# Layer norm sums computed a stage ahead, and three graph stages rewritten as software pipelines

## The chip, the cores and the metric

One core of a Trainium2 chip runs the whole program. The metric is the device time of one execution in microseconds (us). PE is TensorE, DVE is VectorE, ACT is ScalarE, POOL is GpSimd, SP is SyncE, which here only issues DMAs.

## The reference, cut to what matters

The input x is 16 batches of 512 rows of 128 numbers, float32. Eight layers follow each other, each as x = x + layer(layernorm(x)). The first layer (two graph aggregations and an LSTM) and the second (a mixture of experts), and the eigenvectors U of the graph Laplacian, are not touched by the change. The others are these:

```python
# spectral filter (L1 gnn)
agg = einsum('mn,bnd->bmd', U.T, f); h = relu(agg @ W1 + b1); out = einsum('nm,bmd->bnd', U, h @ W2 + b2)
# slice attention (L1 ffn): per batch row softmax weights, 8 heads of 64 slices, attention among the slices
# graph attention (L2 gnn)
Wh = f @ W; s1 = Wh @ a1; s2 = Wh @ a2
e = leaky_relu(s1[:, :, None] + s2[:, None, :], 0.2); e = where(adj == 0, -inf, e)
out = softmax(e, -1) @ Wh
# routed experts (L2 ffn): one of 32 small experts per row
# diffusion (L3 gnn), 8 Euler steps, x0 = f, h = f @ fc_in_w.T + fc_in_b
h = h + dt * (alph * 0.5 * (adj @ h - h) + h @ w_eff - h + x0)
# mixture (L3 ffn): shared expert and the best 2 of 4 experts
```

The layer norm is (x - mean) / sqrt(var + 1e-5) over the 128 numbers of a row.

## The kernel before, in words

X, all of x, stays in SBUF as 64 tiles of 128 rows (`TILES`), four tiles (`TQ`) to a batch, 16 batches (`B`). Each layer is a stage, a function that writes one instruction stream for each engine (`nc` blocks). The streams are ordered by semaphores alone (`wait_ge`, `then_inc`), in the order written out by hand, and all engines meet between two stages. All matmuls of the stages below are float32 except where `BF` stands. `P8` is the eight PSUM banks, each 128 x 512 float32.

- `back_transform` (L2362) turns the eigenvectors of the tridiagonal matrix into those of the graph. SP loads X back from DRAM at L2395. DVE scales U (L2484), copies a product (L2487), and walks through seven doublings (L2495 to L2506), in each of which it waits for PE twice.
- `Normalised` (L2569) is the layer norm of the spectral, graph attention and diffusion stages. It works one batch ahead: DVE computes mean, differences, squares, their sum and the variance of batch b+1 in the middle of batch b, ACT takes the root (`root`, L2621), DVE waits for it and writes the normalised rows. PE waits at L2612 until the rows of the batch before have been added to X, so no two batches are under way at once.
- `gnn_spectral` (L2669): for each batch, in a hardware loop (`Fori`), PE aggregates with U (L2695, four matmuls of 512 columns), ACT copies, PE multiplies by W1 (L2698), ACT applies relu, PE multiplies by W2 and adds b2 by a matmul of one row (L2702, L2703, four pairs), ACT copies, PE multiplies by UT (L2708, 16 matmuls of 128 columns), DVE adds to X (L2742). Each step waits for the one before.
- `RowNorms` (L2754) is the layer norm of slice attention and of the routed experts, and `Mixture` (L1213) has the same thing: at the start of the stage DVE sums all 8,192 rows (`means`, L2769, L1278), ACT squares tile after tile with a running sum (`squares`, L2781, L1465) and takes the root (L2784, L1468), DVE forms the scale and shift, and ACT then normalises each batch (`rows`, L2799, L1474).
- `slice_attention` (L2804) and `routed_experts` (L3273) are pipelines already, written out without loops; the second alternates between `units` of a batch and an eighth of the experts.
- `graph_attention` (L3148): for each batch PE transposes the rows, multiplies by W (L3186) and by the two vectors (L3189, L3190), ACT copies (L3211 to L3213), DVE forms e in passes over 128 x 2048 elements: scores (L3245, four parts), leaky relu (L3247), mask (L3233), row maximum (L3250). ACT takes exp with row sums (L3217), PE transposes the weights (L3195, 16 tiles, a bank per group of four), ACT copies each bank (L3223), PE multiplies by Wh (L3201, 16 matmuls), DVE divides and adds to X. One batch at a time.
- `diffusion` (L3492): M holds the step matrix. For each batch PE transposes the rows and multiplies by fcT (L3532), DVE writes the state hT (L3595) and x0 (L3596). In each of 8 steps PE transposes hT (L3537) and multiplies it by w2 (L3539), ACT copies the transposed state (L3560), PE multiplies by M (L3542, four matmuls), DVE adds x0 (L3602). In the first step the root of the next batch stands in ACT's stream ahead of the copy.
- `mixture` (L2639) runs `Mixture` as the last stage, `store` writes X out.

One matmul of 512 columns in float32 is recorded as two instructions, one of 128 columns as two, a transpose as one.

Of the kernel before, what the change touches and what calls it, by code (L numbers as in the profile page):

```python
# [12 lines left out]
N = 512  # L13
# [1199 lines left out]
class Mixture:  # L1213
# [5 lines left out]
    def __init__(self, nc, C, G, sb, sem, W, hidden, E, dims, beside, work=None, xn=None):  # L1219
# [13 lines left out]
        if hidden:  # L1233
# [6 lines left out]
            sb(n, [128, TILES]) for n in ("nmean", "ssq", "var", "sd", "rs", "nmr", "tmp"))  # L1240
        self.eps = sb("eps", [128, 1])
# [35 lines left out]
    def means(self, v):  # L1277
        v.tensor_reduce(self.nmean[:, :], self.G.X[:, :, :], AX.X, ALU.add)  # L1278
        v.memset(self.eps[:, :], LN_EPS)
        v.drain()  # L1280
        v.tensor_scalar(self.nmean[:, :], self.nmean[:, :], -1.0 / D, None, ALU.mult)
        v.drain().then_inc(self.mean_ready, 1)
# [176 lines left out]
    def scalar(self, act):  # L1459
        P8, X, E = self.C.psum, self.X, self.E  # L1460
        act.wait_ge(self.mean_ready, 1)
        for t in range(TILES):
# [899 lines left out]
def back_transform(nc, C, G):  # L2362


    with ExitStack() as ctx:
# [22 lines left out]
        ut_turned, ut_copied = sem("ut_turned"), sem("ut_copied")  # L2388
        uu_ready, uu_copied, step_ready, stepped = sem("uu_ready"), sem("uu_copied"), sem("step_ready"), sem("stepped")
# [88 lines left out]

        @block.vector
        def _(v):  # L2480
# [4 lines left out]
            d().then_inc(scaled, 1)  # L2485
            v.wait_ge(gram_ready, 1)
# [82 lines left out]
class Normalised:  # L2569
# [3 lines left out]
    def __init__(self, nc, C, G, sb, sem, bank=7, turn=True):  # L2573
        self.C, self.G, self.bank, self.turn = C, G, bank, turn
        self.xn = sb("xn", [128, TQ, D])
        self.xt = sb("xt", [128, TOK]) if turn else None
        self.sq = sb("ln_sq", [128, TQ, D])
        self.mean, self.var, self.sd, self.rs, self.tmp = (
            sb(n, [128, TQ]) for n in ("ln_mean", "ln_var", "ln_sd", "ln_rs", "ln_tmp"))
        self.var_ready, self.sd_ready = sem("ln_var_ready"), sem("ln_sd_ready")  # L2580
        self.added = sem("added")
        self.xn_ready, self.xt_turned, self.xt_ready = sem("xn_ready"), sem("xt_turned"), sem("xt_ready")

    def rows(self, b):
        return self.G.X[:, bass.ds(b * TQ, TQ), :]

    def vector(self, v, b):
        x = self.rows(b)
        wide = [128, TQ, D]
        v.tensor_reduce(self.mean[:, :], x, AX.X, ALU.add)  # L2590
        v.drain()
        v.tensor_scalar(self.mean[:, :], self.mean[:, :], 1.0 / D, None, ALU.mult)
        v.drain()
        v.tensor_tensor(self.xn[:, :, :], x, self.mean[:, :].unsqueeze(2).broadcast_to(wide), ALU.subtract)
        v.drain()
        v.tensor_tensor(self.sq[:, :, :], self.xn[:, :, :], self.xn[:, :, :], ALU.mult)
        v.drain()
        v.tensor_reduce(self.tmp[:, :], self.sq[:, :, :], AX.X, ALU.add)
        v.drain()
        v.tensor_scalar(self.var[:, :], self.tmp[:, :], 1.0 / D, LN_EPS, ALU.mult, ALU.add)  # L2600
        v.drain().then_inc(self.var_ready, 1)
        v.wait_ge(self.sd_ready, b + 1)
# [3 lines left out]
        v.tensor_tensor(self.xn[:, :, :], self.xn[:, :, :], self.rs[:, :].unsqueeze(2).broadcast_to(wide), ALU.mult)  # L2606
        v.drain().then_inc(self.xn_ready, 1)
# [1121 lines left out]
```

## Time and profile before

| | us |
|---|---|
| median of 3 runs (12768.63 to 12771.18) | 12770.2 |
| the profiled execution, as timed | 12774.61 |
| its span, first to last instruction | 12772.8 |
| PE busy | 7571.0 (59%) |
| DVE busy | 7779.6 (61%) |
| ACT busy | 3423.6 (27%) |
| mean granted clock of PE | 0.638 |

The page also shows the span in 40 slices of 319 us. These are three of its lines:

```
PE   6776777766655795910444444201357854787779
DVE  6666666665666888886888888778643544322211
PEclk5555555555555897955555555555677876899978
```

Each digit is a tenth of full use in that slice. PEclk is the clock that PE was granted, where 5 is half speed (1.2 GHz) and 9 is nearly full speed (2.4 GHz). The last eleven digits are the seven stages from `back_transform` to `mixture`. The figures before them belong to stages that are not touched.

### The profile page before, as it was taken

The numbers are of one execution on the slowest core, as the hardware profiler recorded it, in microseconds if no ns is written. First come the engines' busy times: TensorE is split into PE (matmuls) and PEld (weight loads), VectorE is DVE, ScalarE is ACT, GpSimd is POOL, SyncE is SP. The second block draws the span as 40 slices with busy tenths as digits, with TensorE's granted clock in tenths as the row PEclk, the third lists the DMA queues.
The fourth block names the chain that finished last, engine by engine and source line by source line (L and its number), as shares of the span: only waits on it lengthen the run. The fifth ranks groups of instructions, "written<-read, shape, count | busy, mean of one in ns | idle before, by whom it ended". The sixth has DMA issues, their size and how long they took to land. (4 is left out here: it accounts for less than half of the span.)

```text
span 12772.8 us, 137965 instructions
## 1 busy us (share of the span) xinstructions
PE 7571.0 (59%) x28050; PEld 5080.5 (40%) x28056; DVE 7779.6 (61%) x33515; ACT 3423.6 (27%) x11308; POOL 514.6 (4%) x757
## 2 busy tenths in 40 slices
PE   6776777766655795910444444201357854787779
PEld 5666666666555563300222222101235433333332
DVE  6666666665666888886888888778643544322211
ACT  2222222232222554600333333100002323410033
POOL 0000000000000342300000000000000000000000
PEclk5555555555555897955555555555677876899978
DMA  0000000000000000000000000000000000000000
GB/s 20 1 1 0 1 0 0 1 1 1 1 1 1 15 1 1 0 0 15 1 1 1 1 1 1 1 0 0 0 14 3 1 4 0 4 4 0 0 3 13
DMA packets 38271, 35.49 MB, mean 3 GB/s; under 512 B 10138, under 2 KB 29928, under 8 KB 37355
## 3 DMA queue, kind: packets, MB, share of 16 engines
q1 hardware_dynamic: 37616, 29.02, 0.8%
q14 instruction: 521, 4.27, 0.1%
q8 instruction: 134, 2.20, 0.1%
HBM read 20.53 MB, written 8.48 MB: 2 GB/s over the span
## 5 line engine op out<-in xcount | busy, mean ns | idle before, releaser
L754 PE MATMUL banks<-st_sgn,st_add 128*128 128x384 bf16 x768 | 367.4, 478 | 1087.8 <-ACT st_sgn L792 1087.8
L268 PE MATMUL banks<-tri_pair_p,ones 128*128 128x1 f32 x1022 | 299.5, 362 | 1199.3 <-DVEq L434 1146.9
L792 ACT ACTIVATE st_sgn<-st_ring 128x384 bf16<-128x384 f32 x768 | 401.3, 523 | 1468.7 <-DVEq L948 1468.7
L415 DVE CUSTOM_DVE_ANT_0 tri_work<-banks,tri_row 128x512 f32<-128x512 f32 (+3 forms) x1279 | 654.3, 553 | 217.2 <-PE banks L211 141.6
L268 PEld LDWEIGHTS banks<-tri_pair_p,ones 128*128 128x128 f32 x1022 | 256.0, 311 | 1281.1 <-DVEq L434 1198.8
L241 PE MATMUL banks<-ident,tri_cur_hot 128*128 128x128 f32 x2558 | 722.5, 449 | 0.0
L2168 PE MATMUL banks<-ident,ZR 128*128 128x128 f32 x96 | 21.6, 418 | 1148.7 <-PEq L1195 671.9
L910 DVE SCALAR_TENSOR_TENSOR st_w<-st_x,st_d,st_ring 128x192 f32<-128x192 f32 (+1 forms) x1278 | 534.7, 418 | 179.8 <-issue 121.0
L754 PEld LDWEIGHTS banks<-st_sgn,st_add 128*128 128x128 bf16 x768 | 80.3, 105 | 1367.0 <-issue 1367.0
L241 PEld LDWEIGHTS banks<-ident,tri_cur_hot 128*128 128x128 f32 x2558 | 606.1, 333 | 0.0
L262 PEld LDWEIGHTS banks<-tri_ZU,tri_cur_hot 128*128 128x128 f32 x2398 | 568.9, 333 | 0.0
L262 PE MATMUL banks<-tri_ZU,tri_cur_hot 128*128 128x12 f32 (+14 forms) x2398 | 523.5, 350 | 0.0
L3542 PE MATMUL banks<-l3g_M,l3g_h 128*128 128x512 f32 x1024 | 494.6, 628 | 34.8 <-ACT l3g_h L3560 34.8
L3602 DVE TENSOR_TENSOR l3g_hT<-banks,l3g_x 128x512 f32<-128x512 f32 x128 | 88.5, 692 | 642.5 <-PE banks L3542 642.5
L931 DVE SCALAR_TENSOR_TENSOR st_ring<-st_ring,st_e,st_w 128x192 f32<-128x192 f32 x1026 | 429.0, 418 | 80.5 <-issue 4.6
L2168 PEld LDWEIGHTS banks<-ident,ZR 128*128 128x128 f32 x96 | 19.6, 226 | 1149.4 <-issue 1149.4
L327 ACT COPY tri_ZU<-tri_Z 128x4 f32<-128x4 f32 (+3 forms) x511 | 99.8, 195 | 1331.1 <-DVEq L468 1331.1
L319 ACT ACTIVATE tri_sc<-tri_ZU,tri_f 128x4 f32<-128x4 f32 (+3 forms) x511 | 151.8, 297 | 1069.1 <-DVEq L425 924.1
L1704 PE MATMUL banks<-leaf_h,UT 128*128 128x128 f32 (+3 forms) x1280 | 389.7, 420 | 25.1 <-POOLq L1798 24.4
L731 PE MATMUL banks<-st_same,st_add 128*128 128x192 bf16 x1536 | 402.1, 364 | 1.1 <-ACT st_same L795 1.1
L312 ACT COPY tri_row<-banks 128x256 f32<-128x256 f32 (+1 forms) x895 | 278.2, 311 | 382.6 <-PE banks L241 375.5
L795 ACT ACTIVATE st_same<-banks 128x384 bf16<-128x384 f32 x768 | 362.7, 472 | 5.0 <-PE banks L758 5.0
(1023 smaller groups left out, 19817.6 us busy)
## 6 DMA issues: line engine op xcount, KB each, us to landing
x<-X SPq DMA_DIRECT2D x1, 4096.0 KB, 15.9
out<-X SPq DMA_DIRECT2D x1, 4096.0 KB, 15.9
tri_adj_rows<-in_adj SPq DMA_DIRECT2D x1, 1024.0 KB, 5.5
tri_adj_cols<-in_adjT SPq DMA_DIRECT2D x1, 1024.0 KB, 7.7
U<-in_adjT SPq DMA_DIRECT2D x1, 1024.0 KB
UT<-in_l0g_WihT SPq DMA_DIRECT2D x1, 1024.0 KB
ZTP<-in_l0g_WhhT SPq DMA_DIRECT2D x1, 1024.0 KB
l2g_mask<-in_adj SPq DMA_DIRECT2D x1, 1024.0 KB, 5.1
```

Source lines behind the costliest of these rows:

```text
L241: last = pe.matmul(P8[:, bank, b * 128:(b + 1) * 128], wide(b), C.ident[:, :], start=True, stop=True)
L262: pe.matmul(P8[:, 6, 0:2 + 2 * j], wide(b), ZU[:, b, 0:2 + 2 * j], start=(b == ph), stop=(b == 3))
L268: pe.matmul(P_sum, C.ones[:, :], pair_p[:, :], start=True, stop=True).then_inc(p_summed, 1)
L415: v.tensor_tensor_reduce(work[:, b, c:N], PA[:, b, c:N], row[:, c:N], 1.0, 0.0, ALU.mult, ALU.add, q4[:, b:b + 1])
L731: pe.matmul(counts[:, s, 0:W], add[:, kind, :], same[:, (t - 1) // 2 % 4, (t - 1) % 2, :], start=False, stop=False, skip_group_check=True)
L754: pe.matmul(sums(c), add[:, EACH, :], flat(sgn[:, c % 8, :, :]), start=True, stop=False, skip_group_check=True)
L792: act.activation(sgn[:, c % 8, :, :], ring[:, r:r + 2, :], ACT.Sign).then_inc(signed, 1)
L795: act.activation(flat(same[:, (c - 1) % 4, :, :]), sums(c - 1), ACT.Abs).then_inc(same_made, 1)
L910: stt(w[lanes, :], x[lanes, slot, :, :].rearrange("p c j -> p (c j)"), dm[lanes, t:t + 1], p1[lanes, :], ALU.subtract, ALU.mult)
L931: stt(row(t)[lanes, :], p2[lanes, :], em[lanes, t:t + 1], w[lanes, :], ALU.mult, ALU.add)
L1704: last = pe.matmul(o, self.wih[:, p - 1, g * D:(g + 1) * D], self.h[s][:, k:nw * p:p], start=True, stop=(k == 0))
L3542: last = pe.matmul(P8[:, 4, :], h[:, m, :], M[:, m, :], start=False, stop=(m == 3))
```

## The change

- Row sums move. A new class `RowSums` sums the rows of one batch on DVE (`means`) and on ACT (`squares`), into one of two pairs of buffers that outlive the stages. Every stage calls it for the stage that follows, batch by batch, after it has added to X. `back_transform` does so for the spectral stage, on an ACT that had no stream there. Each stage is left with the root, the scale and shift and the normalising. `Normalised` is gone.
- The spectral filter becomes a pipeline without loops, in which PE works on four batches in turn with double buffers. b2 is loaded 128 times and added by DVE instead of by a matmul.
- Graph attention becomes a pipeline. W has a 129th column, W a1, so that s1 comes with Wh; DVE's four first passes add mask, s1 and s2 at once, so the separate mask pass is gone. The division and the addition to X are one instruction per tile.
- Diffusion takes two batches side by side, in turns, step by step, without loops.

The diff, cut to its core:

```diff
@@ back_transform
+        @block.scalar
+            act.wait_ge(x_loaded, 16)
+            for b in range(B):
+                sums.squares(act, b)
...
             d().then_inc(scaled, 1)
+            v.wait_ge(x_loaded, 16)
+            sums.means(v, 0)
+            sums.means(v, 1)
             v.wait_ge(gram_ready, 1)
             v.tensor_copy(VT[:, :, :], P8[:, 0:4, :])
...
                 d().then_inc(factor_ready, 1)
+                sums.means(v, 2 + 2 * s)
                 v.wait_ge(x_ready, s + 1)
...
                 d().then_inc(x_copied, 1)
+                sums.means(v, 3 + 2 * s)
@@ RowSums
+    def means(self, v, b):
+        t = slice(b * TQ, (b + 1) * TQ)
+        v.tensor_reduce(self.nmean[:, t], self.G.X[:, t, :], AX.X, ALU.add)
+        v.drain()
+        v.tensor_scalar(self.nmean[:, t], self.nmean[:, t], -1.0 / D, None, ALU.mult)
+        v.drain().then_inc(self.mean_ready, 1)
+    def squares(self, act, b):
+        act.wait_ge(self.mean_ready, b + 1)
+        if b:
+            act.drain()
+        for q in range(TQ):
+            t = b * TQ + q
+            act.activation(self.junk[:, q, :], self.G.X[:, t, :], ACT.Square, bias=self.nmean[:, t:t + 1],
+                           accum_out=self.ssq[:, t:t + 1])
@@ slice_attention
                     ln.rows(act, i + 4, xn[(i + 4) % 5]).then_inc(xn_ready, 1)
+                if was:
+                    ln.next.squares(act, i - 1)
                 if on:
                     act.wait_ge(att_turned, i + 1)
...
                     d().then_inc(added, 1)
+                    ln.next.means(v, i - 1)
@@ routed_experts
+                if c == 5 and b >= 2:
+                    ln.next.squares(act, b - 2)
+            ln.next.squares(act, B - 2)
             summed_out(B - 1)
+            ln.next.squares(act, B - 1)
...
                 v.drain().then_inc(added, 1)
+                ln.next.means(v, b)
```

The new orders of the engines. In the spectral stage, PE (each line with its waits):

```python
for i in range(B + 3):   # if the batch exists
    agg(i)               # waits xn_ready(i), agg_copied(i-2)
    lin1(i - 1)          # waits agg_copied(i-1), h_ready(i-3)
    lin2(i - 2)          # waits h_ready(i-2), o_ready(i-4)
    y(i - 3)             # waits o_ready(i-3), added(i-5)
```

ACT in the same turn copies agg(i), applies relu to i-1, normalises i+2 and squares i-4. DVE adds b2 to i-2, adds i-3 to X and sums its rows.

In graph attention, for i from -3 to 15, each item only where its batch exists:

```python
# PE
transposes of att(i), 4 groups   # wait att_ready(i); group 3 waits for ACT's copy of group 0
Wh and s1, s2 of i + 2           # wait xt_ready(i+2), wh_copied(i+1), e_ready(i+1)
transposes of xn(i + 3)          # wait xn_ready(i+3), xt_ready(i+2)
y(i)                             # waits for all four copies of i, added(i-1)
# ACT
4 copies of att(i) transposed; 2 copies of Wh(i + 2) (waits lin_ready), drain; exp(i + 1) (waits e_ready);
copy of xt(i + 3); rows(i + 4); squares(i - 1)
# DVE
e(i + 2) (waits wh_copied(i+2), att_ready(i)); then 1/sum, X update and means of i (waits y_ready(i))
```

In diffusion, for i from 0 to 7 (pairs), n from 0 to 7 (steps), s in 0, 1:

```python
# PE
wait state_ready[s]; turn(s); w2 matmul; if n == 4: inputs(i + 1, s); wait h_copied[s]; 4 matmuls by M
# after the steps: for s in 0, 1: wait state_ready[s]; turn(s)
# inputs: wait xn_ready; 4 transposes; wait xt_ready; matmul by fcT
# ACT
wait turned[s]; copy h[s]; if n == 2: rows of the next pair; if n == 4: copy xt; if n == 6: squares of the last pair
# DVE
for s in 0, 1: wait h0_ready[s]; hT[s]; x0[s]   (start of the pair)
for n, s: wait stepped[s]; hT[s] = P8 + x0[s]
for s in 0, 1: wait turned[s]; X += P8; means
```

## Rows read from the trace of the kernel before

**Rows 1.** Windows by stage: busy us (instructions) of PE, PEld, DVE, ACT, POOL; clock; DMA.
```profile
9532.50:9831.10 298.60, 241.73 (x928) 165.92 (x928) 85.04 (x208) 31.49 (x64) 0.00 (x0) 0.80 0.00 0
10386.90:10893.90 507.00, 224.98 (x1122) 188.56 (x1122) 239.76 (x370) 153.87 (x304) 0.00 (x0) 0.61 0.01 2
10893.90:11298.10 404.20, 349.43 (x1008) 152.45 (x1008) 124.21 (x168) 168.79 (x386) 2.31 (x3) 0.88 0.01 3
11298.10:12236.50 938.40, 729.76 (x1956) 306.32 (x1956) 199.14 (x385) 90.72 (x163) 0.00 (x0) 0.93 0.00 1
12236.50:12772.80 536.30, 459.42 (x1056) 159.00 (x1056) 85.93 (x131) 221.72 (x500) 0.14 (x1) 0.78 0.03 10
10990.00:11290.00 300.00, 300.00 (x792) 109.40 (x789) 94.81 (x140) 101.87 (x156) 0.00 (x0) 1.00 0.00 0
12340.00:12740.00 400.00, 400.00 (x818) 113.03 (x817) 62.79 (x92) 149.29 (x254) 0.00 (x0) 0.86 0.00 0
```

**Rows 2.** Timeline of the spectral stage: start us, duration us, engine, line, operation [idle before].
```profile
9538.51 6.48 PE L2695 MATMUL banks<-U,l1g_xn 128*128 128x512 f32 x8 [10.13 <-DVEq L2748]
9631.53 3.70 PE L2695 MATMUL banks<-U,l1g_xn 128*128 128x512 f32 x8 [0.98 <-DVEq L2744]
```

**Rows 3.** Timeline of the graph attention stage: its first exp, a middle batch, the last.
```profile
10419.07 0.72 ACT L3217 ACTIVATE l2g_att<-l2g_e,l2g_nm 128x512 f32<-128x512 f32 x1 [7.77 <-DVEq L3253]
10632.99 0.72 ACT L3217 ACTIVATE l2g_att<-l2g_e,l2g_nm 128x512 f32<-128x512 f32 x1 [7.76 <-DVEq L3253]
10635.99 3.67 PE L3195 MATMUL banks<-ident,l2g_att 128*128 128x128 f32 x16 [13.31 <-ACTq L3218]
10640.34 3.84 PE L3201 MATMUL banks<-l2g_wh,l2g_attT 128*128 128x128 f32 x32 [0.68 <-ACT l2g_attT L3223]
10647.53 2.07 PE L3186 MATMUL banks<-l2g_w,l2g_xt 128*128 128x128 f32 x8 [0.68 <-ACT l2g_xt L2626]
10650.97 2.05 PE L3190 MATMUL banks<-l2g_xt,l2g_wa 128*128 128x512 f32 x2
10869.39 2.29 DVE L3247 SCALAR_TENSOR_TENSOR l2g_e<-l2g_e 128x2048 f32<-128x2048 f32 x1
```

**Rows 4.** Timeline of the diffusion stage: first step of a batch, and a later one.
```profile
11614.66 5.40 PE L3542 MATMUL banks<-l3g_M,l3g_h 128*128 128x512 f32 x8 [3.02 <-ACT l3g_h L3560]
11620.87 0.66 PE L3537 MATMUL banks<-ident,l3g_hT 128*128 128x128 f32 x4 [0.81 <-DVEq L3603]
11622.23 3.68 PE L3542 MATMUL banks<-l3g_M,l3g_h 128*128 128x512 f32 x8
11626.72 0.66 PE L3537 MATMUL banks<-ident,l3g_hT 128*128 128x128 f32 x4 [0.81 <-DVEq L3603]
```

**Rows 5.** Timeline where slice attention, routed experts and the last mixture begin.
```profile
9856.56 1.86 SPq L2868 DMA_DIRECT2D l1f_blog<-l1f_blog_parts  x3
9867.66 1.65 ACT L2799 ACTIVATE l1f_xn<-X,l1f_nmr,l1f_rs 128x128 f32<-128x128 f32 x4
10924.82 1.28 ACT L2784 ACT_TABLE_LOAD   x1
10928.68 3.19 ACT L2799 ACTIVATE l2f_xn<-X,l2f_nmr,l2f_rs 128x128 f32<-128x128 f32 x8 [2.22 <-DVEq L2794]
12243.74 0.43 SPq L1265 DMA_DIRECT2D l3f_w<-in_l3f_sw  x1
12274.69 3.19 ACT L1474 ACTIVATE l3f_xn<-X,l3f_nmr,l3f_rs 128x128 f32<-128x128 f32 x8 [2.67 <-DVEq L1291]
```

**Rows 6.** Groups of instructions: count | busy us, mean ns | idle before: the row squares.
```profile
L2781 ACT ACTIVATE l2f_xn<-X,l2f_nmean 128x128 f32<-128x128 f32 x64 | 24.7, 388 | 15.2 <-DVEq L2772 14.8
```

**Rows 7.** DMA issues: count, KB each, us to landing: the reload of X.
```profile
X<-x SPq DMA_DIRECT2D x1, 0.5 KB, 17.0
```

**Rows 8.** Timeline of the back transformation: X's load issued, the doublings' first pass.
```profile
9359.33 0.78 SPq L2395 DMA_DIRECT2D X<-x  x1
9374.33 0.69 DVE L2496 TENSOR_TENSOR back_SU<-back_S,back_down 128x512 f32<-128x512 f32 x1 [2.30 <-POOLq L2421]
```

More of the change, by code:

```diff
@@ L1213, with __init__ @@
 class Mixture:
-    def __init__(self, nc, C, G, sb, sem, W, hidden, E, dims, beside, work=None, xn=None):
+    def __init__(self, nc, C, G, sb, sem, W, hidden, E, dims, beside, work=None, xn=None, sums=None):
         self.C, self.G, self.W, self.hidden, self.E, self.dims, self.beside = C, G, W, hidden, E, dims, beside
@@ L1461, in scalar @@
         act.wait_ge(self.mean_ready, 1)
-        for t in range(TILES):
+        for t in range(0 if self.sums else TILES):
             if t and t % 8 == 0:
@@ L2712, in _ @@
         @block.scalar
         def _(act):
+            ln.roots(act)
             act.wait_ge(loaded, 64)
[L2716 to L2725 removed]
@@ L2727, in _ @@
-            ln.root(act, 0)
-            with act.Fori(0, B - 1) as b:
-                batch(b, True)
-            batch(B - 1, False)
+            act.wait_ge(ln.norms_ready, 1)
+            for b in range(2):
+                ln.rows(act, b, xn[b]).then_inc(xn_ready, 1)
+            for i in range(B + 3):
+                if i < B:
+                    act.wait_ge(agg_ready, i + 1)
+                    if i >= 2:
+                        act.wait_ge(lin1_ready, i - 1)
+                    act.copy(agg[i % 2][:, :], P8[:, i % 2, :]).then_inc(agg_copied, 1)
+                if 1 <= i <= B:
+                    b = i - 1
+                    act.wait_ge(lin1_ready, b + 1)
+                    if b >= 2:
+                        act.wait_ge(lin2_ready, b - 1)
+                    act.activation(h[b % 2][:, :], P8[:, 2 + b % 2, :], ACT.Relu, bias=b1[:, :]).then_inc(h_ready, 1)
+                if i + 2 < B:
+                    ln.rows(act, i + 2, xn[i % 2]).then_inc(xn_ready, 1)
+                if i >= 4:
+                    ln.next.squares(act, i - 4)
@@ L3440, in tt @@
                 v.drain()
-            ln.means(v)
+            ln.first(v)
             v.wait_ge(masks_made, 1)
@@ L3478, in add_back @@
                 v.drain().then_inc(added, 1)
+                ln.next.means(v, b)
             for u in range(U):
@@ new lines, in inputs, with turn @@
+            def inputs(i, s):
+                pe.wait_ge(xn_ready[s], i + 1)
+                for q in range(TQ):
+                    last = pe.transpose(P8[:, 4 * s, cols(q)], xn[s][:, cols(q)], C.ident[:, :])
+                last.then_inc(xt_turned[s], 1)
+                pe.wait_ge(xt_ready[s], i + 1)
+                pe.matmul(P8[:, 4 * s + 1, :], fcT[:, :], xt[s][:, :], start=True, stop=True).then_inc(h0_ready[s], 1)
+            def turn(s):
+                for q in range(TQ):
+                    last = pe.transpose(P8[:, 4 * s + 2, cols(q)], hT[s][:, cols(q)], C.ident[:, :])
+                last.then_inc(turned[s], 1)
```

606 lines of the change are left out of this document (308 added, 298 removed).

## The prediction

> **What bounds the kernel now.** I read the page first (which slices of the span the touched stages fill, and which engine is busy there), then busy time by stage, then the timeline of one batch in each rewritten stage, last the openings of the stages. The stages of the change fill the last 3,413 of 12,773 us; the rest is untouched. The table by stage [rows 1] shows that none of the three rewritten stages keeps an engine full: spectral has PE busy 242 of 299 us, at a granted clock of 0.80 of full; graph attention 225 of 507, at 0.61; diffusion 730 of 938, at 0.93. The reason is order: one batch at a time passes from engine to engine. In the two windows with full pipelines PE is busy all the time ([rows 1], its last two lines). In the timelines the reader is to look at the wait in brackets: PE waits 13.31 us for exp in graph attention [rows 3], 0.81 us for DVE in every diffusion step and 3.02 us in each batch's first step [rows 4]. The openings show the other loss: ACT begins to normalise 35 to 38 us after slice attention, routed experts and mixture begin, behind row sums of all of X [rows 5, 6].
>
> **Prices.** A float32 matmul of 512 columns takes PE (3.70 - 0.28)/4 = 0.86 us at the full clock, 0.28 being the end of the last one behind its issue [rows 2]; one of 128 columns (3.84 - 0.28)/16 = 0.22 [rows 3]. At the half clock these double: 2.05 with its end for one of 512 columns [rows 3]. One DVE pass over 128 x 512 takes 0.69 us [rows 8], 0.77 with its drain; over 128 x 2048 2.29 [rows 3]. Sums of one batch by the new class: DVE 0.77 + 0.25 = 1.02 us, ACT four squares at 0.39 [rows 6] and a drain, 1.75 us. Rows of one batch: 3.19/8 x 4 = 1.6 us on ACT [rows 5].
>
> **Spectral.** A batch needs 3.42 + 0.86 + 4 x 0.22 + 16 x 0.22 = 8.7 us of PE; the four one-row matmuls for b2 are gone. ACT has two copies (1.2), rows (1.6) and squares (1.75) in that time, DVE 2.6 us, and each result is asked for a whole turn after it is made. So PE sets the pace: 16 x 8.74 = 140 us. The first aggregation starts as before, 6 us into the stage, at the half clock (6.48 instead of 3.70 [rows 2]), +3. Behind the last matmul come DVE's addition, means and ACT's squares, and the meeting of the engines: 5 us. Together 154 against 298.6 [rows 1]: **-145**. If the clock fell as in the last window of [rows 1], to 0.86 with PE busy throughout, the 140 would be 163.
>
> **Graph attention.** DVE per batch: e in four parts (2.6, from 0.69 each), two passes of 2.29, a negation: 7.5 us; then 2.3 us for the X update and means, hidden behind a wait. ACT: four copies 2.1, Wh 0.85, exp 3.0 (from its start at 10632.99 to PE's at 10635.99 [rows 3]), xt 0.5, rows 1.6, squares 1.75: 9.8 us. PE: 2.0 + 1.8 + 0.5 + 3.6 = 7.9 us at the full clock. No engine has more than 10, but two rings of waits are longer. The one: e(k) done, PE's Wh and s (1.8 + 0.27), ACT's copies (0.85), e(k+1) (7.5): 10.6 us. The other goes through ACT's order: Wh copies 0.85, exp 3.0, xt 0.5, rows 1.6, squares 1.75, first copy of the turned weights 0.6, PE's fourth group of transposes 0.5, Wh and s 2.1, handovers 0.3: **11.2 us**. In it PE waits some 3 us ahead of the fourth group, and [rows 4] show what follows a wait of 3.02 us: the M matmuls take 5.40 instead of 3.68, at 1.2 GHz. With the fourth group and Wh at that clock (0.9 and 3.9, from 3.67 for four groups and 2.07, 2.05 [rows 3]) the ring is 13.3 us. I take 13.3; the ends are 11.2 and 15 (PE at the half clock throughout: 15.8 us of work). The first exp began 32 us into the stage [rows 1, 3]; without the mask pass and with the norms ready at once I take 27.5. After the last e there are exp, transposes, y, update, sums and the meeting: 18. So 27.5 + 15 x 13.3 + 18 = 245 against 507: **-262** (-294 to -236).
>
> **Diffusion.** PE's step for a batch: transposes and w2 from 11620.87 to 11622.23, 1.36, and M 3.42 [rows 4]: 4.78 us, where the step now takes 5.85 (11620.87 to 11626.72). With two batches in turns, the other batch's 4.78 us cover DVE's 1.1; ACT's copy lies beside w2 as now. 128 x 4.78 = 612. The rest: 16 last turns 8; 14 inputs at n = 4, where PE waits for ACT's copy with nothing else queued, 0.5 + 0.86 + 0.9 = 2.3 each, 32; seven changes of pair. There DVE does hT, X and two sums, X and two sums, hT and x0 in a row, some 6.1 us behind PE's last matmul, while PE has 1.0 us of turns: 5.1 us idle, and after it the half clock (5.40 against 3.68, 1.7 lost): 7 x 6.8 = 48. The work ahead of the first step (weights, M, norms, two inputs at the half clock) I estimate at 28, the end at 7. Sum 735 against 938.4: **-203** (-185 to -223: the change of pair may cost 4 to 9, the inputs 1.4 to 3 each). Rows and squares in ACT's stream (1.75 at most) lie within 4.78 - 0.6 of idle; only if that is gone would they delay a copy.
>
> **Openings.** Mixture: first rows at 12274.69; then only the weights are waited for, the last of them issued at 12243.74 [rows 5], landed by about 12246.5: **-28**. Routed experts: first rows at 10928.68, 34.8 us into the stage [rows 1, 5]; left are loads, casts and scales, near 9.5 us: **-25**. Slice attention: its folding and its bias hold DVE until 9856.56, where SP sends the parts on; scales 2.4 and ACT's copies 2.8 follow, so the rows start near 9861.8 instead of 9867.66 [rows 5]: **-6**. Two of these stages then pay at their end for the next stage's sums, 1.0 + 1.9: **+6** in all. Within their pipelines I cost the sums at nothing: in routed experts PE is full and DVE and ACT are a third busy [rows 1], in the window from 10990; in slice attention both have waits longer than 1.75 us each turn. If that cover were gone, 16 turns of up to 1.75 us would cost 28 each.
>
> **Back transformation.** This gets worse. X's load is issued at 9359.33 [rows 8] and lands 17.0 us later [rows 7], 9376.3. DVE now stops for it ahead of its copy of VT. It then sums two batches (2.0) and does the 4.4 us of copies; the first doubling starts at 9382.8 instead of 9374.33 [rows 8]: **+8.5** (5 to 12). The other 14 sums fit in waits for PE.
>
> **Sum.** -145 - 262 - 203 - 28 - 25 - 6 + 6 + 8.5 = -654.5. The profiled execution took 12774.6 us, so 12120; it stands 4.4 above the median, so **12116**.
>
> **Rivals.** (a) PE's clock holds in graph attention: the ring is 11.2 us, 12084. For it: PE is 70% busy there; against it: the 3.02 us of [rows 4] were enough. (b) The clock does not hold in full stages: 0.86 with PE never idle is what the last window of [rows 1] shows, against 1.00 in the one before it. That window has matmuls with few rows or 64 columns; the new streams have none, which speaks against. Spectral +23, diffusion's 652 us of PE at 0.86 +106: 12245. (c) ACT changes its function table twice a batch where squares now stand between exps, in slice and graph attention. A load is 1.28 us [rows 5]: 2 x 1.28 x 32 = 82, 12198. Against it: in routed experts 64 squares ran after graph attention's exp, and the one load stands behind them, ahead of the root. The Trainium skill, "ScalarE: Activation LUTs", section on table sets, lets cheap functions sit in every set but does not name square among its examples, and prices a switch at about 2.66 us with its drain; by that it would be +170. The rows decide against a switch. (d) The pairs do not overlap in diffusion, since the streams are in order and a late copy of one batch holds the other: the pace stays 5.85 and 128 x 1.07 = 137 are not won: 12253. (e) The other side: the three stages lose their loops, and instructions must be delivered once for each batch. They have 2,128 + 2,918 + 4,460 = 9,506 recorded instructions [rows 1]; if delivery held them up by over 654.5/9,506 = 0.069 us each, the kernel would be slower than before; at 0.1 us it would be 12116 + 951 = 13067. Against it: routed experts and mixture are written out already, and PE is never idle in their windows. The Trainium skill, "Runtime: NRT & Kernel Launch", section on instruction fetch, even has taken branches as the dearer thing; no row here prices that.
>
> **Chances.** My forecast 0.60 (its own range 12075 to 12165), (a) 0.17, (b) 0.10, (c) 0.03, (d) 0.04, (e) 0.03, and 0.03 for sizes wrong in ways I do not see. The range 12045 to 12230 holds the forecast, (a) and (c) and leaves (b), (d) and (e) outside. A measurement of this kernel can tell 0.2%, 26 us, from no change. Faster 0.97: all but (e). Of (e)'s 0.03 I give 0.01 to a delay that just eats the gain, 0.02 to slower.
>
> **What would show it.** Right: spectral near 154 us with PE full; diffusion steps 4.8 us apart with gaps of 5 us after every 16; graph attention's exps 13 us apart with PE waiting for ACT ahead of the fourth group; no table load between exp and square; the first doubling 8 us later. Wrong: a graph ring under 11 or over 15 us, a granted clock under 0.9 in diffusion, "issue" waits in the new streams, or slice attention longer per turn than before.

## The result, and the profile after

The changed kernel takes 12085.0 us (median, 12074.9 to 12090.3) where the kernel before takes 12770.7: ratio 0.9461, 95% interval 0.9449 to 0.9474. The prediction's 12116 was 31 us too high and its range held the time. The ring of graph attention (a ring is a closed chain of waits, once around which is one period) was shorter than forecast. Its opening, and the mixture, differed from the forecast too. The total lies at rival (a)'s 12084, but not for rival (a)'s reason, as the part on the prediction shows.

The profiled execution has a span of 12088.0 us (12772.8 before). Busy time of the seven stages that the change touches, in the order of [rows 1], with the mixture's window here up to the end of the span; columns are window, length, busy time of PE, its weight loads, DVE, ACT and POOL, granted clock, DMA share, GB/s:

```profile
9358.60:9544.70 186.10, 121.20 (x392) 75.42 (x392) 66.29 (x86) 26.38 (x128) 12.19 (x44) 0.77 0.08 23
9544.70:9697.40 152.70, 141.84 (x800) 102.58 (x800) 37.55 (x72) 71.64 (x225) 0.00 (x0) 0.97 0.01 2
9697.40:10249.10 551.70, 429.75 (x1636) 237.66 (x1636) 293.68 (x369) 202.35 (x461) 1.74 (x5) 0.86 0.01 2
10249.10:10472.50 223.40, 153.33 (x994) 132.64 (x994) 157.36 (x235) 152.12 (x436) 0.03 (x1) 0.81 0.02 6
10472.50:10855.80 383.30, 350.04 (x1008) 152.66 (x1008) 128.80 (x196) 169.40 (x387) 2.28 (x3) 0.91 0.01 3
10855.80:11590.60 734.80, 665.08 (x1956) 311.53 (x1956) 139.03 (x233) 138.71 (x340) 0.00 (x0) 0.96 0.01 2
11590.60:12088.00 497.40, 449.19 (x1056) 156.47 (x1056) 77.10 (x129) 196.36 (x372) 0.14 (x1) 0.82 0.04 10
```

Graph attention keeps PE busy for 69% of its time (44% in [rows 1]), spectral 93%, diffusion 91%. Two things are gone: time in which PE stood, and half clock while it worked. In diffusion, with the same 1,956 instructions, PE's standing time fell from 208.7 to 69.8 us and its busy time from 729.8 to 665.1, as the granted clock rose from 0.93 to 0.96. In spectral the two fell from 56.9 to 10.9 and from 241.7 to 141.8. There 38.7 us of PE's busy time before were the one-row matmuls for b2, so b2's move to DVE has a part in the 145.9 us, and no run here separates it from the pipeline. Against the prediction (a stage runs from SP's first load of it to SP's first load of the next):

| stage | before | after | change | predicted |
|---|---|---|---|---|
| back transformation | 173.2 | 186.1 | +12.9 | +8.5 |
| spectral | 298.6 | 152.7 | -145.9 | -145 |
| slice attention | 555.8 | 551.7 | -4.1 | -6 and 3 at its end |
| graph attention | 507.0 | 223.4 | -283.6 | -262 |
| routed experts | 404.2 | 383.3 | -20.9 | -25 and 3 at its end |
| diffusion | 938.4 | 734.8 | -203.6 | -203 |
| mixture and store | 536.3 | 497.4 | -38.9 | -28 |

**Spectral.** A turn of the pipeline in the timeline (start, duration, engine, line, operation; in brackets the idle time before it), to be read beside [rows 2]:

```profile
9600.24 3.60 PE L2717 MATMUL banks<-U,l1g_xn 128*128 128x512 f32 x8
...
9603.67 1.02 PE L2724 MATMUL banks<-l1g_agg,l1g_w 128*128 128x512 f32 x2
...
9604.53 1.05 PE L2731 MATMUL banks<-l1g_w,l1g_h 128*128 128x128 f32 x8
...
9605.42 3.74 PE L2740 MATMUL banks<-l1g_o,UT 128*128 128x128 f32 x32
...
9609.00 1.45 PE L2717 MATMUL banks<-U,l1g_xn 128*128 128x512 f32 x3
```

No PE row has a bracket: PE waits for nothing, and the next aggregation starts 8.76 us after this one (predicted 8.74).

**Graph attention.** PE's rows over two batches:

```profile
10351.56 4.16 PE L3215 MATMUL banks<-l2g_wh,l2g_attT 128*128 128x128 f32 x32
10355.56 1.47 PE L3189 MATMUL banks<-ident,l2g_att 128*128 128x128 f32 x12
10359.12 1.03 PE L3189 MATMUL banks<-ident,l2g_att 128*128 128x128 f32 x4 [2.09 <-ACT l2g_attT L3230]
10359.94 1.93 PE L3198 MATMUL banks<-l2g_w,l2g_xt 128*128 128x129 f32 x8
10361.66 1.53 PE L3199 MATMUL banks<-l2g_xt,l2g_wa 128*128 128x512 f32 x2
10363.02 0.60 PE L3207 MATMUL banks<-ident,l2g_xn 128*128 128x128 f32 x4
10363.46 3.74 PE L3215 MATMUL banks<-l2g_wh,l2g_attT 128*128 128x128 f32 x32
10367.04 1.48 PE L3189 MATMUL banks<-ident,l2g_att 128*128 128x128 f32 x12
10371.40 0.66 PE L3189 MATMUL banks<-ident,l2g_att 128*128 128x128 f32 x4 [2.88 <-ACT l2g_attT L3230]
10371.89 1.06 PE L3198 MATMUL banks<-l2g_w,l2g_xt 128*128 128x129 f32 x8
10372.78 1.02 PE L3199 MATMUL banks<-l2g_xt,l2g_wa 128*128 128x512 f32 x2
```

The wait is where the prediction put it, ahead of the fourth group of transposes, for ACT's first copy. But only the first of the two is followed by the half clock (Wh 1.93 and s2 1.53 instead of 1.06 and 1.02). The periods, from exponential to exponential, vary with it. Apart from the first and the last they are 10.6 us where neither Wh nor s2 runs at the half clock, 11.5 to 11.9 where s2 and at most the end of Wh do, and 12.1 to 12.8 where both do. From the first exponential at 10281.88 to the last batch's first one at 10451.97 are 15 periods, 11.34 us in the mean: the ring without clock loss is 11.2 in the prediction, with it in every batch 13.3. The other half of the ring is ACT's wait, in its chain of waits from 10290 to 10430:

```profile
ACT l2g_wh L3235 <- PE banks L3199: 27.4, 12, 3.7
ACT l2g_attT L3230 <- PE banks L3189: 0.7, 3, 0.2
```

ACT stands for 2.3 us per batch until PE's s2 matmul, L3199, is done, though it copies only the Wh results ahead of that.

The stage's opening, up to the first exponential, takes 32.8 us; before the change it was 32.1, and the prediction had 27.5. The rows show why:

```profile
10276.05 2.06 PE L3198 MATMUL banks<-l2g_w,l2g_xt 128*128 128x129 f32 x8 [8.18 <-DVEq L3282]
10277.90 1.92 PE L3199 MATMUL banks<-l2g_xt,l2g_wa 128*128 128x512 f32 x2
...
10279.85 0.65 ACT L3235 COPY l2g_wh<-banks 128x258 f32<-128x258 f32 x2 [9.51 <-PE banks L3199]
...
10281.88 0.72 ACT L3241 ACTIVATE l2g_att<-l2g_e,l2g_nm 128x512 f32<-128x512 f32 x1
```

The first batch's scores are ready when PE starts the second batch's Wh, at 10276.05. ACT's order puts the copy of that Wh, and a table load of 1.28 us, ahead of the exponential.

**Diffusion.** Steps of one batch are 4.81 us apart (10935.31 to 10940.12 to 10944.93, the w2 matmuls), where they were 5.85 [rows 4]. A change of pair:

```profile
10963.95 0.69 DVE L3662 TENSOR_TENSOR l3g_hT<-banks,l3g_x 128x512 f32<-128x512 f32 x1 [4.12 <-PE banks L3586]
...
10964.76 0.69 DVE L3629 TENSOR_TENSOR X<-X,banks 128x512 f32<-128x512 f32 x1
10965.62 0.69 DVE L2595 TENSOR_REDUCE row_mean<-X 128x4 f32<-128x512 f32 x1 [0.17 <-issue]
...
10966.67 0.69 DVE L3629 TENSOR_TENSOR X<-X,banks 128x512 f32<-128x512 f32 x1
10967.53 0.69 DVE L2595 TENSOR_REDUCE row_mean<-X 128x4 f32<-128x512 f32 x1 [0.17 <-issue]
...
10968.59 0.75 DVE L3655 TENSOR_SCALAR l3g_hT<-banks,l3g_fcb 128x512 f32<-128x512 f32 x1
...
10969.76 1.12 PE L3569 MATMUL banks<-ident,l3g_hT 128*128 128x128 f32 x4 [4.38 <-DVEq L3657]
...
10970.67 1.92 PE L3581 MATMUL banks<-l3g_hT,l3g_w 128*128 128x512 f32 x2
```

DVE adds and sums two old batches before it starts a new one; PE waits 4.38 us and then runs at 1.2 GHz (1.92 for w2, 1.02 in a full step).

**Back transformation.** DVE's first sum, to be read beside [rows 7, 8]:

```profile
9375.68 0.69 DVE L2595 TENSOR_REDUCE row_mean<-X 128x4 f32<-128x512 f32 x1 [12.53 <-DMA X<-x]
...
9382.17 0.69 DVE L2510 TENSOR_TENSOR back_SU<-back_S,back_down 128x512 f32<-128x512 f32 x1
```

DVE stands for 12.53 us until X has landed. The first doubling starts 23.5 us after the load's issue instead of 15.0: the 8.5 of the prediction. The other 4.4 us are in the update of U behind it.

**Function tables.** ACT's table loads from 9355 on, by line, with count, busy time and mean ns:

```profile
L2630 ACT ACT_TABLE_LOAD x3 | 3.8, 1283 | 5.0 <-PEq L57 5.0
L3034 ACT ACT_TABLE_LOAD x1 | 1.3, 1283 | 0.0
L3241 ACT ACT_TABLE_LOAD x1 | 1.3, 1283 | 0.1
L3595 ACT ACT_TABLE_LOAD x1 | 1.3, 1283 | 1.8 <-PEq L57 1.8
L1511 ACT ACT_TABLE_LOAD x1 | 1.3, 1283 | 0.0
```

Seven in all, at roots (L2630), exps and the sigmoid, and none at a Square, L2606: rival (c) is out. The kernel before had 37, nearly all from graph attention's turns between root and exp. First rows are normalised 9.2 us into the mixture and 10.5 into routed experts, where it was 38.1 and 34.7.

### The profile page after: what moved, and what is told of

Read it like the earlier page. It is cut to its first block and busy times, and to the rows that moved or that the text cites. A ratio compares the mean times of both kernels' runs of the same rounds, so it can differ in the third digit from the quotient of the medians.

```text
span 12088.0 us, 135374 instructions
## 1 busy us (share of the span) xinstructions
PE 7331.7 (61%) x27794; PEld 4966.7 (41%) x27800; DVE 7600.1 (63%) x33178; ACT 3511.0 (29%) x11777; POOL 514.9 (4%) x757
```

## The experiments

Each starts from the changed kernel, except e2. A median of one run set is worth some 10 us (the changed kernel's own runs lie within 15.5, and the kernel before, timed beside each set, had medians of 12766.1 to 12775.5), so the stage lengths of the profiled execution decide. Their scatter can be read from stages that an experiment leaves alone: graph attention was 223.4, 217.0, 215.7, 219.3 and 215.8 us (mean 218.2), diffusion 734.4 to 738.9 (mean 736.0), the back transformation 183.3 to 186.1, the mixture without the store 474.4 to 497.1. The differences below are to these means, for the back transformation and the spectral stage to the changed kernel's own 186.1 and 152.7.

| run | median us | ratio, 95% interval | back | spectral | slice | graph | routed | diffusion | mixture |
|---|---|---|---|---|---|---|---|---|---|
| before | 12770.7 | 1 | 173.2 | 298.6 | 555.8 | 507.0 | 404.2 | 938.4 | 519.5 |
| after | 12085.0 | 0.9461, 0.9449-0.9474 | 186.1 | 152.7 | 551.6 | 223.4 | 383.3 | 734.8 | 480.7 |
| e1 | 12167.7 | 0.9528, 0.9512-0.9544 | 173.3 | 182.1 | 556.3 | 234.1 | 406.6 | 729.5 | 525.7 |
| e2 | 12751.2 | 0.9974, 0.9960-0.9988 | 173.2 | 298.1 | 556.2 | 510.4 | 407.5 | 925.1 | 515.0 |
| e3 | 12113.1 | 0.9484, 0.9468-0.9500 | 186.1 | 152.8 | 551.6 | 244.4 | 385.6 | 738.9 | 497.1 |
| e4 | 12242.4 | 0.9584, 0.9568-0.9600 | 183.4 | 154.2 | 552.8 | 217.0 | 387.2 | 898.8 | 484.4 |
| e5 | 12044.6 | 0.9425, 0.9412-0.9438 | 186.1 | 152.7 | 551.6 | 215.7 | 383.8 | 700.4 | 490.9 |
| e6 | 12071.9 | 0.9448, 0.9435-0.9461 | 183.4 | 154.1 | 553.0 | 219.3 | 383.8 | 726.9 | 486.3 |
| e7 | 12081.0 | 0.9457, 0.9444-0.9469 | 186.1 | 154.6 | 553.2 | 219.5 | 383.6 | 735.0 | 490.5 |
| e8 | 12071.4 | 0.9450, 0.9438-0.9463 | 173.2 | 154.1 | 552.7 | 215.8 | 383.9 | 735.1 | 480.7 |
| e9 | 12073.0 | 0.9460, 0.9446-0.9475 | 183.3 | 154.2 | 552.9 | 202.5 | 383.8 | 734.4 | 481.0 |
| e10 | 12067.9 | 0.9450, 0.9436-0.9465 | 186.1 | 152.7 | 551.6 | 205.8 | 383.8 | 737.9 | 484.2 |
| e11 | 12006.5 | 0.9404, 0.9392-0.9417 | 173.3 | 154.1 | 552.8 | 205.9 | 383.6 | 686.8 | 474.4 |
| e12 | 12007.3 | 0.9398, 0.9385-0.9411 | 173.2 | 154.0 | 552.9 | 202.4 | 383.6 | 685.6 | 491.0 |

**e1, each stage sums for itself.**

```diff
-        self.next = RowSums(C, G, sb, sem, at + 1)
+        self.own = RowSums(C, G, sb, sem, at)
+        self.next = NoSums()
```

`first` takes the means of `own` in two halves, `roots` its 64 squares, as the kernel before did; `NoSums` does nothing. The mixture sums for itself as well.

> The changed kernel, but each stage takes its row sums again at its own start, and the back transformation takes none. Theory (the sums on the stage's front were on the path, and handing them on costs only what shares the back transformation): back transformation 13 us shorter than in the changed kernel, spectral stage +27, slice +3, graph attention +24 for the opening and up to -11 for the ring that loses its squares, routed +22, diffusion +12, mixture +29: about +93 in all, 12178 us. Rival (the sums were hidden, and the stages got shorter by their pipelines alone): less than +20, under 12105 us. Rival for the graph attention ring (DVE or the clock sets the period, not ACT's squares): period stays at 11.3 us.

Measured +83 us, not +93. Five of the stages came near what was expected: back -13, spectral +29, slice +5, graph +16, routed +23. The mixture was +40 for +29: PE stands for 60.1 us in it instead of 31.5, which is the 29, and the rest is the clock (0.78 granted). Diffusion was 6 us shorter, not 12 longer. From its first to its last w2 matmul it took 670.9 us instead of 694.8, and the opening ahead of that was 49.8 us instead of 27.1. So in diffusion the handed-on sums save 23 us at the start, and cost 24 in the steps and 4 at the end. PE's waits for DVE at the pair changes show where (this run, then the changed kernel):

```profile
PE banks L3580 <- DVEq L3668: 15.9, 7, 2.3
```

```profile
PE banks L3569 <- DVEq L3657: 31.1, 7, 4.7
```

Without the two means the wait is 2.3 us, and the clock holds behind it (w2 1.02 us at 11046.44; granted clock 1.00 from the first step to the last, 0.98 in the changed kernel): 15.2 us of waiting and some 9 of clock.

In graph attention the opening was 58.5 us instead of 32.8, the 15 periods took 158.7 us (10.58 each) where the five unchanged executions have 164.7 (10.98) in the mean, and the end behind the last exponential was 17.0 instead of 20.8. A period at the full clock is 10.61 us with the squares in ACT's order and without them. Without them PE waits twice, 1.14 and 1.50 us, instead of once for 2.88, and the half clock came in three batches instead of five to eleven.

**e2, the old kernel without its loops.**

```diff
-            with pe.Fori(0, B) as b:
+            for b in range(0, B):
```

The same on all three engines in the three stages, and for the steps of diffusion.

> The kernel before with the loops of the spectral, graph attention and diffusion stages written out, nothing else. Theory (the pipelines bring the time, the loop itself is nearly free): 12770 us, within 20 us, of which at most 1 or 2 us by stage. Rival e (delivery of written-out streams costs): slower by over 20 us. Third (the loops' turns cost, and a part of the gain was the unrolling): faster by over 20 us.

Faster by 21 us against the kernel before in the same set (12772.1), just on the third case's side, with a spread from 12709.6 to 12771.7, more than any other's. The profile doesn't show the loops as the cause. Of its 23 us, 12 lie ahead of the first touched stage, where the code is the same. Spectral is 0.5 us shorter, graph attention 3.4 longer. Diffusion is 13.4 us shorter, but its steps are 5.84 us apart with and without the loops. The difference stands at the changes of batch. A change is 11.21 us instead of 11.33, and a first step without the half clock 8.83 instead of 9.04, in all 5 us that may be the loop over batches; the rest is the clock, since a first step of 10.5 us or more, with the half clock in it, comes 12 times with the loops and 8 times without. Rival (e) is out: the 9,500 written-out instructions cost nothing that can be seen. Of diffusion's 203 us at most some 5 are the loop.

**e3, graph attention's squares twice.**

```diff
                 if i >= 1:
                     ln.next.squares(act, i - 1)
+                    act.drain()
+                    ln.next.squares(act, i - 1)
```

> The changed kernel, but in graph attention each batch's four squares are taken twice, 1.75 us more of ACT for 15 batches. Theory (ACT's ring sets the period of 11.34 us): graph attention +26 us, period 13.1, 12111 us in all. Rival (DVE's ring, 10.2 us of work a batch, sets it, ACT has slack): under +8 us. Rival (the clock sets it: more ACT time means longer waits of PE and half clock in every batch): over +35 us.

Graph attention 244.4, +26 over the mean and the 26 expected; the median +28. ACT's ring sets the period, since what is put into ACT's order comes out in it. But the sum agrees in part by luck. The first two periods (9.3 and 10.6 us) are as without the edit. In the 11 behind them PE waits 3.9 to 4.7 us, the half clock follows each time, and they take 13.6 to 14.5 us, 13.9 in the mean, where 10.61 and 1.75 would be 12.4. So part of the 26 us is the clock, as the second rival had it, in fewer batches.

**e4, one batch after the other.**

```diff
             for i in range(HALF):
-                for n in range(STEPS):
-                    for s in range(2):
+                for s in range(2):
+                    for n in range(STEPS):
```

> The changed kernel, but the two batches of a pair run one after the other in diffusion (the order of the loops alone is changed on PE, ACT and DVE). Theory (the pair hides each batch's wait for DVE's addition behind the other batch's matmuls): the 4.81 us of a step go to about 6.0, 128 steps, and 8 more changes of a batch: +140 us, diffusion 875 us, 12225 in all. Rival (the gain of diffusion came from the inputs taken off the path and from the sums, not from the pairing): under +40 us.

Diffusion 898.8, +163 (the median +157). The steps are 5.84 us apart, and the wait of [rows 4] is back:

```profile
11001.01 0.69 DVE L3660 TENSOR_TENSOR l3g_hT<-banks,l3g_x 128x512 f32<-128x512 f32 x1 [5.15 <-PE banks L3586]
11001.79 0.66 PE L3569 MATMUL banks<-ident,l3g_hT 128*128 128x128 f32 x4 [0.81 <-DVEq L3661]
...
11006.86 0.69 DVE L3660 TENSOR_TENSOR l3g_hT<-banks,l3g_x 128x512 f32<-128x512 f32 x1 [5.15 <-PE banks L3586]
11007.63 0.66 PE L3569 MATMUL banks<-ident,l3g_hT 128*128 128x128 f32 x4 [0.81 <-DVEq L3661]
```

128 x 1.03 = 132 us are the steps; the other 31 I put down to the eight more changes of batch.

**e5, the next pair starts before the old one is added.**

```diff
+            def start(i, s):
...
                 for s in range(2):
                     v.wait_ge(turned[s], i * SN + SN)
-                    x = flat(G.X[:, t:t + TQ, :])
+                    if i + 1 < HALF:
+                        start(i + 1, s)
+                for s in range(2):
+                    x = flat(G.X[:, t:t + TQ, :])
```

`start` makes hT and x0 of a new batch. The last turn goes to the bank of the turned input, so that PE's wait for `added` moves from the next pair's first step to its input.

> The changed kernel, but at a pair's end in diffusion DVE starts each batch of the next pair as soon as the old one's state is turned, and adds both batches to X and takes their means after that; the last turn has a bank of its own, so that PE need not wait for the addition. Theory (DVE's two additions and two means stand on the pair change: 4.38 us of waiting and 1.7 us of half clock behind it): 5.6 us less at each of 7 changes, diffusion 734.8 to about 696, 12046 us in all. Rival (the additions and means only move into the next step and hold up the state there): diffusion under 14 us shorter. Second rival (the wait costs no clock, since it would fall elsewhere): 27 us shorter.

Diffusion 700.4, -36 (median -40). The wait of 4.38 us is 0.63, and the clock stays up:

```profile
10959.96 0.75 DVE L3654 TENSOR_SCALAR l3g_hT<-banks,l3g_fcb 128x512 f32<-128x512 f32 x1 [0.20 <-issue]
...
10961.13 0.66 PE L3571 MATMUL banks<-ident,l3g_hT 128*128 128x128 f32 x4 [0.63 <-DVEq L3656]
...
10961.63 1.02 PE L3581 MATMUL banks<-l3g_hT,l3g_w 128*128 128x512 f32 x2
...
10962.63 0.69 DVE L3629 TENSOR_TENSOR X<-X,banks 128x512 f32<-128x512 f32 x1 [0.21 <-issue]
```

Both additions and sums now lie under PE's next step: the seven waits add up to 4.3 us instead of 31.1, and the other 9 us are clock.

**e6, the input's copy is not waited for.**

```diff
                         turn(s)
+                        if n == 4 and i + 1 < HALF:
+                            inputs(i + 1, s)
                         pe.matmul(P8[:, 4 * s + 3, :], w2[:, :], hT[s][:, :], start=True, stop=False)
-                        if n == 4 and i + 1 < HALF:
-                            inputs(i + 1, s)
...
                         last.then_inc(stepped[s], 1)
+                        if n == 4 and i + 1 < HALF:
+                            first_state(i + 1, s)
```

`inputs` is the transposes alone now, `first_state` the wait for ACT's copy and the fcT matmul.

> The changed kernel, but in the step that turns the next pair's input, PE turns it right behind the state and does the first state's matmul only after this step's matmuls, so that it waits for no copy of ACT. Theory (PE's 0.68 us wait for xt, and the order behind it, stand on the path 14 times): diffusion 12 us shorter, about 723 us. Rival (PE would wait for h's copy instead, as ACT copies h first): under 4 us.

Diffusion 726.9, -9: the 14 waits of 0.68 us, 9.4 in all, and no more.

**e7, ACT copies the turned weights first.**

```diff
             for i in range(-3, B):
                 if i >= 0:
-                    for j in range(4):
...
+                    turned_out(i, 3)
...
                     act.copy(xt[k % 2][:, :], P8[:, 6, :]).then_inc(xt_ready, 1)
+                if 0 <= i + 1 < B:
+                    for j in range(3):
+                        turned_out(i + 1, j)
```

`turned_out` waits for a group and copies it; three of them now stand ahead of rows and squares.

> The changed kernel, but in graph attention ACT copies the first three groups of the turned attention right behind the exponentials, ahead of the rows and squares. Theory (ACT's ring with PE's transposes, 11.34 us, becomes shorter than DVE's 10.2 us of work and waits a batch): period about 10.5, graph attention 12 us shorter, about 211 us (single profiles of it scatter by 6 us). Rival (PE's Wh matmuls wait for the turns' copies anyway, period 11.3): under 3 us. Second rival (ACT now stands and waits for PE's transposes with rows and squares behind it, period 11.9): 8 us longer.

Graph attention 219.5 against a mean of 218.2: nothing, the first rival (its end is 3 us longer than the mean, its 15 periods 2 us shorter). PE's wait for the copies is gone, and another has its place:

```profile
PE banks L3198 <- DVEq L3288: 31.3, 13, 3.2
```

L3288 is DVE's `e_ready`. PE holds back all of Wh until DVE has finished the scores, whose first four passes read the old s2 in its bank. That is the prediction's other ring (scores, Wh and s2, copies, scores), 10.6 us at the full clock, and 10.61 is what its undisturbed periods measure. The mean period stayed at 10.8.

**e8, the sums of the back transformation later.**

```diff
-            v.wait_ge(x_loaded, 16)
-            sums.means(v, 0)
-            sums.means(v, 1)
...
-                sums.means(v, 3 + 2 * s)
+                if s == 0:
+                    v.wait_ge(x_loaded, 16)
+                sums.means(v, 2 * s)
```

> The changed kernel, but the back transformation takes the means of X only once its first doubling is under way, and the last three beside the update of U. Theory (DVE waited for X's load ahead of the first doubling: 8.5 us, the other 4 us are half clock in the update): back transformation 186.1 to about 177.5 us. Rival (the means themselves stand between the doublings): under 3 us shorter.

Back transformation 173.2 us, to the tenth what it was before the change: -12.9 (-11.8 to the mean of the executions with the unchanged stage), not -8.5. All 16 sums are still there. So the second part, 4.4 us of slower update, also hung on the wait and the two sums behind it, which the edit moves together.

**e9, PE waits for the scores only ahead of s2.**

```diff
                     if k:
                         pe.wait_ge(wh_copied, k)
-                        pe.wait_ge(e_ready, k)
...
+                    if k:
+                        pe.wait_ge(e_ready, k)
...
```

Between the two stand the four Wh matmuls, which report to ACT; the s2 matmul behind the wait has a semaphore of its own, for DVE.

> The changed kernel, but in graph attention PE's wait for the scores of the batch before stands behind the Wh matmuls, ahead of the s2 matmul alone, which has a semaphore of its own. Theory now (two rings of nearly one length: ACT's order with PE's transposes, about 10.9 us over five profiles, and scores, Wh, copies, scores, 10.6 to 12.3 by the clock; ACT's still holds here): graph attention 218 us (mean of the unchanged ones) less 0 to 4. Rival (the ring of the scores alone sets the period): 8 us or more shorter.

Graph attention 202.5, -16. My expectation of 0 to 4 was wrong. I had counted the edit for the ring of the scores alone, but s2 stands in ACT's order too: ACT's copies of Wh waited for it (the 27.4 us above) with nothing of it to copy. Of the 16 us, 6.5 are in the opening, 26.2 instead of 32.7, since the first exponential no longer stands behind the second batch's s2. The other 9.3 are in the 15 periods, 155.4 us instead of 164.7. The usual period is 10.47 us, only 0.14 less than the 10.61 of the changed kernel at the full clock; most of the 9.3 is that PE's waits are shorter (1.5 and 0.7 us) and the clock did not fall. ACT's waits from 10290 to 10430 are now

```profile
ACT l2g_att L3244 <- DVEq L3286: 13.5, 14, 2.0
ACT l2g_wh L3238 <- PE banks L3197: 2.5, 13, 0.2
```

and the busy times of 120 us in the middle of the stage

```profile
10300.00:10420.00 120.00, 95.08 (x723) 82.06 (x722) 110.02 (x162) 106.04 (x312) 0.00 (x0) 1.00 0.00 1
```

DVE is busy 110 of 120 us, and from 10290 to 10430 its recorded waits add up to 4.4 us: the period of 10.47 us is DVE's work with its drains. The granted clock is 1.00.

**e10, both edits of graph attention.**

> The two edits of graph attention together: ACT copies the turns first, and PE waits for the scores only ahead of s2. Theory (each alone leaves the other ring): DVE's 9.6 us of work and its drains set the period, 10.3 us instead of 10.9, graph attention about 209 us, 9 less than the mean of the unchanged ones. Rival (DVE already sets the period, both rings have slack): under 3 us shorter, 215 or more.

Graph attention 205.8: 12 shorter than the mean, 3 longer than with the split alone. The 3 us are at the end of the stage (24.1 instead of 21.0, as in e7), the period is the same 10.4. With DVE as the bound, the order of ACT's copies has nothing left to give.

**e11, all five edits.**

> The changed kernel with all five edits: pair change, inputs late, means late in the back transformation, copies first and split wait. Theory (they lie in different stages or at different places of one, so they add up): back transformation 173.2, graph attention 209, diffusion 734.8-34.4-7.9 = 692 us: 64 us below the changed kernel, about 12021 us by its 12085 (the mixture alone scatters by 16 us from profile to profile). Rival (PE's waits only move, and the clock gives the gain back elsewhere): over 12045 us.

12006.5 us, 78 below the changed kernel (ratio to the kernel before 0.9404). Back 173.3, graph 205.9, diffusion 686.8: they add up (-12.9 -12.3 -49.2, where e5 and e6 alone give -45). The mixture, which no edit touches, was 11 below its mean here.

**e12, the same less the copies.**

> The kernel with all five edits less one: ACT's copies in graph attention stand where the changed kernel has them, so that its edit there is the split wait alone. Theory (DVE sets the period of 10.3 us with either order of the copies, and the order only shifts the opening): graph attention 202.5 to 206 us, 0 to 3 less than with all five, 12003 to 12007 us in all. Rival (the copies ahead of the squares still bring something once everything else is in place): graph attention over 207 us.

12007.3 us: the same within the runs' scatter. Graph attention 202.4 as expected; the mixture, at 491.0, was 17 us longer than in e11 and took the 3 us and more back. Either is the best version here, 6.0% under the kernel before.

## Why the prediction was right, and where its sizes were off

**Spectral, right.** The reason (PE full, 8.74 us per batch) is in the rows: 8.76, no wait, and the clock at 0.97 over the stage. Rival (b), a clock of 0.86 in full streams, did not come: spectral had 0.97 and diffusion 0.96.

**Diffusion, right in sum and in parts.** Steps 4.81 (4.78), the two steps at n = 4 with an input 2.16 us longer (2.3), pair changes with 4.4 us idle and the half clock behind (5.1 and 1.7), opening 27.1 (28). e4 shows that the pairing brings 163 us of it. e5 takes away 36 of the 48 us that the sum has for the seven pair changes, e6 the inputs' wait. Rival (d) is out. What the prediction did not see is that the sums, costed there as part of the pair change, cancel their own gain in this stage (e1).

**Graph attention, mechanism right, three terms mis-sized.** The step that was most off is "I take 13.3" (its own terms, 0.9 and 3.9 for 0.5 and 2.1 in the 11.2, make 13.4). The 15 periods took 170.1 us instead of 199.5, and 164.7 as a mean over five executions of the same stage. The ring was costed too long: it measures 10.61 us at the full clock, not 11.2, with the squares at 1.55 instead of 1.75 and nothing for the handovers beside the other terms. The first and the last period are shorter still (9.3 and 7.7), so that by my estimate the 15 would take 155 us without any clock loss, not 168. And the clock was to fall in every batch behind PE's wait, as it did behind 3.02 us in [rows 4]. It fell in 11 of 14 batches of this execution, in 5 to 8 of the four others, often for s2 alone, and cost 15 us instead of 31.5. The opening was too low: 32.8 us for 27.5, because the first exponential stands behind the second batch's Wh and s2 in ACT's order, which the prediction left out. The end was 20.5 for 18. Together 223.4 for 245. The ring itself and its place (the fourth group's wait) are shown by e3, the neighbour ring of 10.6 us by e7 and e1, the opening by e9. That the rewriting of the scores and the order shorten the period from 30.5 us is read from the rows; no run takes them apart.

**The total.** Of the 30 us between forecast and result, graph attention has 21.6, the mixture 10.9, the back transformation -4.4, and the rest small terms. Rival (a), the ring at 11.2 us, gives graph attention 213.5 and 12084 in all. That 12085 lies beside it is luck: the clock did fall, and the mixture made up for it.

**Openings, near.** Routed -20.9 for -22, slice -4 for -3. The mixture came out at -39. PE stood in it for 60.1 us before and 31.5 after, 28.6 less for the prediction's 28; the other 10 are the granted clock (0.79 before, 0.83 after), which moves from execution to execution. e1 returns +23, +5 and +40. That the sums are free inside full pipelines holds for routed experts and slice attention (their turns kept their length, 30.7 us in slice attention before and after), not for graph attention, where squares are in ACT's ring. There e1 gave back 6 us in the periods, by the clock, and 4 at the end, of the 26 that its opening cost. In diffusion the sums cost 28 us and save 23 (e1).

**Back transformation, too low by 4.4.** The wait and its 8.5 us are as said. The cost of what PE does afterwards was left out: U's update took 96.9 us instead of 92.5 in the same instructions, and e8 removes that with the wait. The rows say only that more of its matmuls ran at half clock (granted 0.89 instead of 0.92); why the pause and the sums ahead of it decide over them stays open.

**Rival (e)** is out by e2, and (c) by the table loads.

## What to carry to other kernels

In a pipeline the engines' busy times give the floor, but a ring of waits sets the pace: write down each ring with its semaphores, and when one is cut, work out the next one in both before expecting a gain (e7 brought nothing, e9 brought 16 us with one wait moved behind four matmuls, 6.5 of them in the opening). Split what a run gains into opening, periods and end, and the periods into those at the full and at the half clock, before naming its cause. A semaphore that reports two results at once makes the reader of the first wait for the second. Work that is handed to another stage is free only where it is not in the ring and not between two batches: put it behind the instructions that release the other engines (e5, e8), and look for the first place where it waits for a load.

## What the runs showed of the hardware

The length of PE's wait does not alone tell whether the clock falls. In graph attention 1.2 GHz came after a wait of 2.09 us and 2.4 GHz after one of 2.88, twelve us later; in diffusion each of seven waits of 4.4 to 4.7 us was followed by the half clock, each of seven of 2.3 us (e1) by the full one. Around the wait in graph attention stand transposes, 1.48 us before it and 0.66 behind it; no run takes their part from it, and no row here gives the rule. In graph attention with waits of 1.5 and 0.7 us a batch (e9) the granted clock was 1.00 over 120 us; with 1.14 and 1.50 (e1) it fell in three batches.

The mixture has the same instructions in the changed kernel and in all its variants but e1, and took 474.4 to 497.1 us. PE stood for 31.5 or 31.6 us in each of the eleven; the granted clock was 0.84 in the shortest and 0.80 in the longest, and that is the whole difference. So a gain below 20 us is to be read from its own stage.
